# Experts moved from a stage of their own into the planned tasks of the net, and key copies read by one transfer

### What is the reference?

```python
# layer 0, per batch item: 256 tokens x 128 channels
combined = concat([nx, evidence, anchor])                  # evidence: attention over 1601 context rows
router_probs = softmax(combined @ router_W + router_b)     # 3 experts
h = silu(einsum('btc,ecr->bter', combined, e_w1) + e_b1)
expert_out = einsum('bter,erh->bteh', h, e_w2) + e_b2
routed = sum(expert_out * router_probs[..., None], axis=-2)
g = sigmoid(silu(combined @ gate_w1 + gate_b1) @ gate_w2 + gate_b2)
x = x + g * (routed @ out_w + out_b)
# layer 1: shifted-window self attention, top-16 cross attention over 1601 rows, SwiGLU
# layer 2: self attention, cross attention, GELU MLP
# layer 3: cross attention to the context
```

### What was edited?

The stage `experts` is gone. Its work becomes tasks of `plan`, one set for each batch, with a rank for batch 0 ahead of all else and one for batch 1 behind batch 0's first projection, self attention and query projection. The engines' functions for these tasks do the arithmetic of the old stage, with hidden blocks made two to a PSUM bank. `nx` and `ev` live on through the net; the experts' other tiles share space with the net's top-k and side tiles, so the first top-k scores and the first two side transfers wait for batch 1's `eadd`. The loads and the zeroing that `experts` held run in `evidence`. `load_k` reads the three copies of a group's keys in one transfer with a repeated source. The planned lengths of SP's issues are changed.

```diff
 def load_k(sp, tile, k_parts, b, g, loaded):
-    for j in range(PARTS):
-        sp.dma_start(tile[j * PARTS * D:(j + 1) * PARTS * D, :, :], k_parts[b, :, HQ * g:HQ * g + HQ, :]).then_inc(loaded, 16)
+    sp.dma_start(tile[0:ROWS_QK, :, :],
+                 k_parts[b:b + 1, :, HQ * g:HQ * g + HQ, :].broadcast_to([PARTS, PARTS * D, HQ, k_parts.shape[-1]])
+                 ).then_inc(loaded, 16)
...
+    def expert(b):
+        rank = -3000 if b == 0 else -985
+        for i in range(4):
+            free = [(("eturnC", b - 1), 0.1)] if b > 0 else []
+            add("PE", ("eh", b, i), 1.8 if i < 3 else 0.9, free, rank, ("early", ("eh", b, i)))
+            add("ACT", ("esilu", b, i), 1.0 if i < 3 else 0.5, [(("eh", b, i), 0.2)] + ([(("esilu", b, i - 1), 0)] if i > 0 else []),
+                rank, None, [("eh", b, i)])
+        add("POOL", ("ebias", b), 6.4, [(("ebias", b - 1), 0)] if b > 0 else [], rank)
+        for qt in range(QT):
+            add("PE", ("ey", b, qt), 1.4, [(("esilu", b, 2), 0.15)], rank, ("early", ("ey", b, qt)))
+            add("DVE", ("eroute", b, qt), 1.2, [(("ey", b, qt), 0.2), (("ebias", b), 0.15)], rank, None, [("ey", b, qt)])
...
+        add("DVE", ("eadd", b), 1.0, [(("eout", b), 0.2), (("etanh", b), 0.15)], rank, None, [("eout", b)])
...
-        add("SP", ("store", b, t), 0.3, [(("lo", b, t), 0.15)] + ([(("vadd", b, t), 0.15)] if both else []), rank)
+        add("SP", ("store", b, t), 2.6 if both else 1.5, [(("lo", b, t), 0.15)] + ([(("vadd", b, t), 0.15)] if both else []), rank)
...
-            add("SP", ("vload", l, a), 0.06, keys + passed, base - 4)
-            add("SP", ("vrest", l, a), 0.12, keys + ([last] if a > 0 else []), base - 4)
+            add("SP", ("vload", l, a), 0.5, keys + passed, base - 4)
+            add("SP", ("vrest", l, a), 1.0, keys + ([last] if a > 0 else []), base - 4)
...
-                add("SP", ("kload", l, n), 0.2, freed + keys, base - 4 + g)
+                add("SP", ("kload", l, n), 0.4, freed + keys, base - 4 + g)
...
-            add("SP", ("qload", l, n), 0.06, freed + ready, base - 4 + g)
+            add("SP", ("qload", l, n), 0.4, freed + ready, base - 4 + g)
...
+                if l == "x" and i == 0 and n == 0:
+                    after = after + [(("eadd", B - 1), 0.1)]
...
-            add("SP", ("shiftD", l, n), 0.06, [(("shiftC", l, n), 0.15)], -2000)
+            add("SP", ("shiftD", l, n), 0.7, [(("shiftC", l, n), 0.15)], -2000)
...
-                after = [(("shiftD", l, n), 2.0)] if u == 0 else [(("st", l, n, u - 1), 0)]
+                after = [(("shiftD", l, n), 1.6)] if u == 0 else [(("st", l, n, u - 1), 0)]
...
-        add("SP", ("sidein", j), 0.06, begun + ([(("side", j - SIDE), 0.2)] if j >= SIDE else []), rank)
+        begun = begun + ([(("eadd", B - 1), 0.1)] if j < SIDE else [])
+        add("SP", ("sidein", j), 0.45, begun + ([(("side", j - SIDE), 0.2)] if j >= SIDE else []), rank)
...
-        add("SP", ("sidekeep", j), 0.12, [(("sidelo", j), 0.15)], rank)
+        add("SP", ("sidekeep", j), 1.1, [(("sidelo", j), 0.15)], rank)
 
     for b in range(B):
-        ready = []
+        ready = expert(b)
```

More of the change, by code:

```diff
@@ L341 @@
 SIDE = 2
+EXPERTS = 3
 SIDE_ITEMS = [(layer, b, r, min(T, LC - r)) for layer in range(3) for b in range(B) if (layer, b) != (0, 0) for r in range(0, LC, T)]
@@ L399, in plan @@
         side_of[layer, b] = j
+    def expert(b):
[9 more added lines that the diff above has]
+            add("DVE", ("eroute", b, qt), 1.2, [(("ey", b, qt), 0.2), (("ebias", b), 0.15)], rank, None, [("ey", b, qt)])
+        add("PE", ("egate", b), 0.8, [(("esilu", b, 3), 0.15)], rank, ("early", ("egate", b)))
+        add("ACT", ("etanh", b), 0.5, [(("egate", b), 0.2)], rank, None, [("egate", b)])
+        add("PE", ("eturn", b), 0.45, [(("eroute", b, qt), 0.15) for qt in range(QT)], rank, ("early", ("eturn", b)))
+        free = [(("eout", b - 1), 0.1)] if b > 0 else []
+        add("ACT", ("eturnC", b), 0.4, [(("eturn", b), 0.2)] + free, rank, None, [("eturn", b)])
+        add("PE", ("eout", b), 0.9, [(("eturnC", b), 0.15)], rank, ("early", ("eout", b)))
+        add("DVE", ("eadd", b), 1.0, [(("eout", b), 0.2), (("etanh", b), 0.15)], rank, None, [("eout", b)])
+        if b > 0:
+            add("POOL", ("eones", b), 0.3, [(("eadd", b), 0.15)], rank)
+        return [(("eadd", b), 0.1)]
     def small(b, t, after):
@@ L432, in small @@
             add("PE", ("projv", b, t), 0.8, ready, rank, (one, ("projv", b, t)))
-            add("DVE", ("vadd", b, t), 0.5, [(("projv", b, t), 0.2)], rank, None, [("projv", b, t)])
-        add("SP", ("store", b, t), 0.3, [(("lo", b, t), 0.15)] + ([(("vadd", b, t), 0.15)] if both else []), rank)
+            ones = [(("eones", b), 0.1)] if b > 0 and t == 0 else []
+            add("DVE", ("vadd", b, t), 0.5, [(("projv", b, t), 0.2)] + ones, rank, None, [("projv", b, t)])
+        add("SP", ("store", b, t), 2.6 if both else 1.5, [(("lo", b, t), 0.15)] + ([(("vadd", b, t), 0.15)] if both else []), rank)
         return [(("store", b, t), 2.2)]
@@ L655, in arrange, with net @@
     return order, slot, before, end
-def net(nc, X, gates, columns, w, cols, rows, v_rows, shared, store, dram_of, x_out, weights_ready):
+def net(nc, X, gates, columns, w, cols, rows, v_rows, shared, store, dram_of, x_out, weights_ready, nx, ev, route_probs, b2_rows,
+        b2_ready, expert_cols):
     lanes = {lane: Steps(lane) for lane in LANES}
@@ L688, in net @@
         probs = sb("probs", [128, P_RING, HQ * T])
-        below = sb("below", [128, 3, BANK], BF16)
-        rest = sb("rest", [128, 2, LC])
+        NB = 2 * EXPERTS + 1
+        space = sb("space", [128, 3 * BANK // 2 + 2 * LC])
+        below = space[:, 0:3 * BANK // 2].bitcast(BF16).rearrange("p (k n) -> p k n", n=BANK)
+        rest = space[:, 3 * BANK // 2:].rearrange("p (k n) -> p k n", n=LC)
+        expert_hidden = [space[:, b * NB * T:(b + 1) * NB * T].rearrange("p (k n) -> p k n", n=T) for b in range(B)]
+        term = space[:, B * NB * T:B * NB * T + (EXPERTS - 1) * C].rearrange("p (k n) -> p k n", n=C)
         top_a, top_b = sb("top_a", [128, 2, HQ * QT, 8]), sb("top_b", [128, 2, HQ * QT, 8])
@@ L707, in net @@
         inverse = [sb(f"inverse{b}", [128, QT]) for b in range(B)]
-        side_in = [sb(f"side_in{i}", [128, T]) for i in range(SIDE)]
         side_rows = [sb(f"side_rows{i}", [128, QT, VW]) for i in range(SIDE)]
-        side_value = [sb(f"side_value{i}", [128, T]) for i in range(SIDE)]
-        side_parts = [sb(f"side_parts{i}", [128, PARTS, T], BF16) for i in range(SIDE)]
+        side_space = sb("side_space", [128, SIDE * (2 * T + PARTS * T // 2)])
+        side_in = [side_space[:, i * T:(i + 1) * T] for i in range(SIDE)]
+        side_value = [side_space[:, (SIDE + i) * T:(SIDE + i + 1) * T] for i in range(SIDE)]
+        side_parts = [side_space[:, 2 * SIDE * T + i * PARTS * T // 2:2 * SIDE * T + (i + 1) * PARTS * T // 2].bitcast(BF16)
+                      .rearrange("p (k n) -> p k n", k=PARTS) for i in range(SIDE)]
+        tanh = [side_space[:, b * T:(b + 1) * T] for b in range(B)]
+        routed = [side_space[:, (B + b) * T:(B + b + 1) * T].rearrange("p (q n) -> p q n", q=QT) for b in range(B)]
+        routed_t = side_space[:, 2 * B * T:(2 * B + 1) * T]
+        mixed_bias = side_space[:, (2 * B + 1) * T:(2 * B + 3) * T].rearrange("p (k n) -> p k n", n=C)
         spare = [tile.rearrange("p k n -> p (k n)") for tile in store["spare"]]
@@ L751, in net @@
         out_stored = sem("out_stored")
+        hidden_made, hidden_ready, y_made, routed_step, expert_taken = (
+            sem(name) for name in ("hidden_made", "hidden_ready", "y_made", "routed_step", "expert_taken"))
+        gate_made, tanh_ready, bias_part, bias_mixed = (
+            sem(name) for name in ("gate_made", "tanh_ready", "bias_part", "bias_mixed"))
+        routed_turned, routed_copied, expert_made, product_ready, x_begun, expert_ones = (
+            sem(name) for name in ("routed_turned", "routed_copied", "expert_made", "product_ready", "x_begun", "expert_ones"))
         def bank(*taker):
@@ L891, in _ @@
                 pool.memset(power[:, :], -0.5).then_inc(set_once, 1)
-                for i, tile in enumerate(v_made + [t[:, :, :] for t in side_rows]):
+                for i, tile in enumerate(v_made[0:1] + [t[:, :, :] for t in side_rows]):
                     pool.memset(v_ones(tile), 1.0).then_inc(set_once, 1)
@@ L948, in side_low, with expert_bias, expert_columns @@
                                        ).then_inc(side_split, 1)
-                does = {"split": split_shift, "root": root, "lo": low_parts, "sidel": side_leave, "sidelo": side_low}
+                def expert_bias(b):
+                    if b == 0:
+                        pool.wait_ge(*b2_ready)
+                    for t in range(b * QT, (b + 1) * QT):
+                        first = t * (2 * EXPERTS - 1)
```

(157 more changed lines are left out.)

180 lines of the change are left out of this document (16 added, 164 removed).

### What does the profiler show before the change?

One profiled execution on the slowest core, in us unless ns is written; L12 is line 12 of the kernel. 1 busy time (PEld: TensorE's weight loads), 2 busy tenths in 40 slices (PEclk: granted clock), 3 DMA queues, 4 the chain that ended last, 5 costly groups with the idle time before them and its releaser, 6 DMA issues.

```text
span 1036.6 us, 27071 instructions; the slowest of 8 cores (1023.5 to 1036.6 us)
## 1 busy us (share of the span) xinstructions
PE 818.4 (79%) x11064; PEld 477.0 (46%) x11064; DVE 760.4 (73%) x1217; ACT 659.9 (64%) x1260; POOL 155.5 (15%) x408
## 2 busy tenths in 40 slices
PE   6559863735776768787776789997999999999997
PEld 4337652413433334333342333464555666566664
DVE  6735123588997989999997997757577688698870
ACT  4132222412676768787753689874777798788897
POOL 3200342213332423200001000001000000000000
PEclk9569875856798989999988899999999899999999
DMA  8578014253235252312103022313132234223200
GB/s 198 117 168 213 14 40 138 67 92 75 67 73 104 69 117 66 91 31 49 37 1 92 3 71 44 79 38 93 39 96 63 66 69 100 48 63 75 56 4 7
DMA packets 73696, 75.92 MB, mean 73 GB/s; under 512 B 10201, under 2 KB 65815, under 8 KB 71447
## 3 DMA queue, kind: packets, MB, share of 16 engines
q1 hardware_dynamic: 73574, 74.20, 30.8%
HBM read 50.20 MB, written 23.86 MB: 71 GB/s over the span
## 4 chain that ended last, share of the span: by engine, by line
PE 43%; DVE 16%; ACT 10%; issue 8%; DMA 5%; SPq 2%; POOL 2%; DVEq 0%; ACTq 0%; POOLq 0%
PE net_psum L1022 13%; PE net_psum L975 12%; PE net_psum L995 9%; ACT net_probs L1148 7%; DVE net_rest L1240 5%; DVE net_top_a L1236 5%; DVE net_top_b L1256 3%; PE net_psum L1003 2%; ACT net_below L1135 2%; DMA net_side_in<-ctx_turned 2%; DVE net_stat_s L1250 1%; PE net_psum L1097 1%; PE net_psum L1106 1%; DMA net_side_in<-ctx_normed 1%; PE net_psum L1033 1%
## 5 line engine op out<-in xcount | busy, mean ns | idle before, releaser
L1148 ACT ACTIVATE net_probs<-net_psum,net_exp_bias_plain 128x512 f32<-128x512 f32 (+1 forms) x464 | 284.2, 689 | 56.0 <-PE net_psum L995 54.0
L1250 DVE TENSOR_REDUCE net_partial<-net_psum 128x1 f32<-128x512 f32 (+1 forms) x416 | 252.4, 662 | 51.9 <-PE net_psum L975 51.1
L975 PE MATMUL net_psum<-ks_cross,qs_cross 128*32 128x512 bf16 (+3 forms) x2304 | 222.5, 340 | 49.4 <-DVE net_rest L1240 38.5
L995 PE MATMUL net_psum<-qs_cross,ks_cross 128*32 128x256 bf16 (+1 forms) x3680 | 229.6, 274 | 20.7 <-ACT net_probs L1148 13.7
L1022 PE MATMUL net_psum<-net_probs,net_values_x 128*32 128x256 f32 (+1 forms) x2496 | 172.2, 390 | 14.2 <-ACT net_probs L1148 11.6
L995 PEld LDWEIGHTS net_psum<-qs_cross,ks_cross 128*32 128x32 bf16 (+1 forms) x3680 | 127.1, 97 | 100.9 <-ACT net_probs L1148 36.9
L1148 ACT ACTIVATE net_probs<-net_psum,net_exp_bias_topk 128x512 f32<-128x512 f32 (+1 forms) x208 | 134.8, 687 | 37.0 <-PE net_psum L1003 36.1
L1135 ACT ACTIVATE net_below<-net_psum 128x512 bf16<-128x512 f32 (+1 forms) x208 | 116.6, 598 | 27.9 <-PE net_psum L995 27.6
L1236 DVE MAX8 net_top_a<-net_psum 128x8 f32<-128x1601 f32 x64 | 116.5, 1821 | 19.8 <-PE net_psum L975 19.6
L975 PEld LDWEIGHTS net_psum<-ks_cross,qs_cross 128*32 128x32 bf16 (+1 forms) x2304 | 76.0, 97 | 115.3 <-DVE net_rest L1240 43.3
L1256 DVE MAX8 net_top_b<-net_rest 128x8 f32<-128x1601 f32 x64 | 116.9, 1826 | 1.7
(11 more groups left out here) (261 smaller groups left out, 903.4 us busy)
## 6 DMA issues: line engine op xcount, KB each, us to landing
ks_cross<-k_cross SPq DMA_DIRECT2D x72, 300.2 KB
k_cross<-net_side_parts SPq DMA_DIRECT2D x30, 192.0 KB
net_values_x<-v_cross SPq DMA_DIRECT2D x12, 432.0 KB, 3.7
v_cross<-net_side_rows SPq DMA_DIRECT2D x30, 144.0 KB
qs_cross<-q_parts SPq DMA_DIRECT2D x24, 150.0 KB, 7.0
q_parts<-w_mod_sb SPq DMA_DIRECT2D x15, 192.0 KB, 2.2
q_parts<-w_first_sb SPq DMA_DIRECT2D x15, 192.0 KB, 2.3
ks_self<-k_self SPq DMA_DIRECT2D x48, 48.0 KB
```

Of the source, the lines that this page charges most:

```text
L975: last = pe.matmul(out[s0:s1, at:at + c1 - c0], qs[l][g][0:ROWS_ALL, h, qt * 128 + s0:qt * 128 + s1], ks[l][g][0:ROWS_ALL, h, c0:c1], star ...
L995: last = pe.matmul(bank("st", l, n, u)[s0:s1, i * width:(i + 1) * width], ks[l][g][0:ROWS_ALL, h, c * 128 + s0:c * 128 + s1], qs[l][g][0:R ...
L1148: act.activation(probs[0:p, slot["probs", l, n, c][0], q0:q0 + BANK], bank("st", l, n, u)[0:p, :], ACT.Exp, bias=exp_bias["topk" if kind = ...
L1250: dve.tensor_reduce(out, psum[:, first_bank, 0:k * width].rearrange("p (k n) -> p k n", k=k), AX.X, ALU.max, negate=True).then_inc(s_free[ ...
```

### What were the times without the change?

| what | value |
|---|---|
| time, median of 3 runs | 1037.25 us (1036.92 to 1040.96) |
| the profiled execution: its time, its span on the slowest core | 1038.44 us, 1036.6 us |
| busy share of the span: PE, DVE, ACT, POOL | 79%, 73%, 64%, 15% |
| transfers: keys of the cross attentions | 72 of 300.2 KB |
| transfers: keys of the self attentions | 48 of 48.0 KB |

### Faster or slower?

The kernel now needs 5.7% more time.

The changed kernel took 1098.49 us in the median (1094.6 to 1100.94, 4 runs) against 1037.09 us before (4 runs): a ratio of 1.0568, 95% interval 1.0537 to 1.0598. It is 61 us slower.

What follows compares the result with a forecast made beforehand. The prediction took latency to bound the kernel where the change acts, and DVE the top-k stretch; about 11 us at the front, 3 from stores, 3 from issues and 4 to 6 from competition made 22: 1037 - 22 = 1015 us (997 to 1031).

Steps and rivals of the forecast that it cites:

- The key copies: Loads of a group's keys: three issues of 1.27 us together become one, about 3 us gained over four groups.
- The front: Up to batch 0's first turn: no wait for batch 1's experts, so it comes near 139.5 us, some 11 us earlier.
- batch 1's stores: Ahead of batch 0's first key load: stores of about 2.8 us no longer stand before it.
- the merged issues: SP's key loads: three issues for one group's keys become one, about 3 us gained over four groups.
- less competition: Batch 0's self attention: less competition there gives perhaps 4 to 6 us more.
- the forecast sum: Start of the top-k stretch: about 22 us earlier, a shift that reaches the end, giving 1015 us.
- The way to a slower kernel: Top-k stretch: batch 1's late DVE work cancels half the gain, idle 21 us doubles: 1047 us; slower by over 0.5%: 0.09.

### Why was the prediction wrong?

The prediction was 1015 us (997 to 1031) with 0.84 for faster; the kernel took 1098.49 us.

**The key copies.** The prediction counted the one transfer as three issues that become one, about 3 us gained over four groups, and gave its landing no cost. This is the step that failed, and it is the main cause of the outcome. The issue did shrink, from 1.27 to 0.77 us for a group of self keys (about 2 us over four groups), but the source is now read as 3 copies of 24 rows, and the transfer's outermost dimension became the repeat of three. Behind a key load three of its packets were under way at a time, 0.19 of the 16 DMA engines were busy, and 80 GB/s flowed. Where three transfers of 24 rows each fetch the copies, eleven or twelve packets were under way, 0.74 of the engines were busy, and 157 GB/s flowed (with a query load in the same window). What SP issued behind a key load then waited, up to 15.59 us in the chain that ended last, where the longest wait for a transfer before was 9.85 us. With three transfers put back and all else as changed, the kernel took 1028.85 us; with the one transfer as the only change to the kernel before, 1106.96 us; with one transfer whose outermost dimension is the 24 rows, 1024.85 us. So the form of that one access pattern costs about 70 us.

The Trainium skill, page "DMA: Bandwidth & Descriptors", section "Why a DMA increments its semaphore by 16 and not by 1", says that a transfer is split over the largest number of engines up to 16 that divides the slowest dimension of both sides; by that section of the Trainium skill an estimate is 3 engines for a source of 3 and a destination of 72, and 12 for 24 rows on both sides. The trace agrees, with three key packets under way at a time and a share of 0.19 (3/16 is 0.19), and with eleven or twelve for 24 rows (a share of 0.75, or 12/16, in a window with no other load). The section "Rules for kernel authors" of the same page of the Trainium skill names a leading repeat of c copies as a pattern that holds the transfer to at most c engines.

**Where the 70 us went.** The same points in four kernels, from the slowest core's traces (us):

| kernel | first expert matmul | first turn of batch 0 | first top-k search | last top-k search | end of span |
|---|---|---|---|---|---|
| before | 115.55 | 150.08 | 211.6 | 615.3 | 1036.6 |
| as changed | 128.77 | 151.98 | 220.9 | 638.1 | 1095.8 |
| changed, three transfers | 117.41 | 138.96 | 206.5 | 604.8 | 1027.5 |
| changed, one transfer with rows outermost | 116.81 | 141.38 | 201.0 | 595.3 | 1016.2 |

The last row is of an execution of 1017.98 us, the shortest of its kernel. Against the kernel with three transfers, the changed one loses 11.4 us before the first expert matmul (the loads queued in `evidence`), 14.4 by the first top-k search, 33.3 by the last one, and 68.3 by the end of the span. The largest part, 35 us, falls after the top-k stretch, where four waits of 11.45 to 15.59 us for `values_x`, the values of the cross attentions, stand in the chain. The new orders put none of this there: the kernel with three transfers has the same orders.

**The front.** The first turn of batch 0 was forecast near 139.5 us, 11 us earlier. With three transfers it came at 138.96 us, with one transfer and rows outermost at 141.38, and with three transfers and the old planned lengths at 142.05, so this term was right or up to 3 us too large; in the kernel as changed it came at 151.98, since the queued loads ate it.

**From there to the top-k stretch.** The prediction added about 3 us because batch 1's stores would no longer stand ahead of batch 0's first key load, about 3 us for the merged issues, and 4 to 6 us for less competition; with the front's 11 us that made 22 in all. With three transfers, where the issues are not merged, the first top-k search came only 5.0 us earlier; with one transfer and rows outermost 10.6 us. So this sum was wrong too. The stores had cost little: with them out of the way, SP waited 2.5 us for batch 0's own store to land, and its next load went out 2.5 us behind that store, where before it was 2.9. Less competition brought nothing either: with three transfers the lead was 11.2 us at the issue of the first self keys (152.87 against 164.11) and 6.5 at the output projection of batch 0's self attention (185.22 against 191.68); with rows outermost it was 9.7 and 9.0. A part of the loss is that batch 1's late work meets batch 0's self attention in SP's queue. ACT's and SP's timelines of the changed kernel with three transfers show one such meeting (start, length, instruction):

```profile
165.84 0.27 ACT L1249 ACTIVATE net_shift_rows_s<-net_psum 24x128 bf16<-24x128 bf16 x1 [1.22 <-PE net_psum L1057]
...
170.77 0.27 ACT L1249 ACTIVATE net_shift_rows_s<-net_psum 24x128 bf16<-24x128 bf16 x1 [0.36 <-DMA qs_self<-net_shift_rows_s]
```

```profile
165.46 1.54 SPq L896 DMA_DIRECT2D q_parts<-w_first_sb  x3
167.05 0.55 SPq L899 DMA_DIRECT2D k_self<-w_first_sb  x1
167.64 0.54 SPq L902 DMA_DIRECT2D v_self<-w_first_sb  x1
168.22 1.48 SPq L890 DMA_DIRECT2D qs_self<-net_shift_rows_s  x2
170.92 1.28 SPq L333 DMA_DIRECT2D ks_self<-k_self  x3
172.30 0.32 SPq L884 DMA_DIRECT2D qs_self<-q_parts  x1
172.66 0.73 SPq L890 DMA_DIRECT2D qs_self<-net_shift_rows_s  x1
```

Batch 0's second shift rows were ready at 166.11 us and went out at 168.22, behind batch 1's stores; the fourth were ready at 171.04 and went out at 172.66, behind key and query loads. These two delays are 2.1 and 1.6 us. Before, the third and fourth were held there too, by 1.2 us (ready at 177.83, out at 179.03) and about 0.6, so the meeting explains some 2 us more than before. The rest of the shortfall is not taken apart.

**In the range, but not by the sum.** With the key loads wide again, the kernel lies inside the forecast range (1028.85 us with three transfers, 1024.85 with rows outermost). That is owed to the width of the range: the forecast sum wanted the top-k stretch 22 us earlier, and it came 5.0 and 10.6 us earlier.

**The way to a slower kernel.** The prediction named batch 1's DVE work pushed into the top-k stretch and a longer idle time there, 1047 us. In the kernel as changed DVE's idle time in 260 us of top-k did grow, from 21 to 30 us, but not by the orders: with the same orders and three transfers DVE is busy 239.40 of the 260 us from 205 us on, as before (238.96 of 260). A slower landing had no place among the named ways.

### What carries over to other kernels?

Merging transfers saves issue time, but look at the dimension that ends up outermost: a repeat of three there took the key loads from 157 to 80 GB/s and cost about 70 us, and with the 24 rows outermost the same merge cost nothing that shows. That form lays the key rows in a tile in another order, and a kernel that keeps it must lay its query rows alike, which no run here tried. Where the landing time of a new transfer decides what waits behind it, price the landing and not only the issue. A start gained by moving one batch's work out of a stage need not reach the next stage whole: here batch 0's first turn came 8.7 to 11.1 us earlier and the top-k stretch 5.0 to 10.6 us.

### What did the runs show of the hardware that was not expected?

The narrow transfer was half as fast as the wide ones, not a quarter: 80 against 157 GB/s at shares of 0.19 and 0.74, so each busy engine moved about twice as much (80/0.19 against 157/0.74, 421 and 212). The packet records say the same: a key row of 12808 bytes took 0.48 us in the median where three were under way at a time, and 0.95 us in the kernel before, where it was eleven or twelve. An estimate from these figures gives 24 rows in turn on each of three engines, 11.5 us, against 6 on each of twelve, 5.7 us. Why a packet takes longer among twelve is not shown.

SP's issues were also long where they stood behind loads still under way: 10.73 us for one load of weights and 3.99 us for a load of 36.6 KB, where the same issues took 0.36 and, in the median, 0.500 us before. That is not special to the narrow form: with three key transfers, three issues of 64 KB rows behind the first key and weight loads took 15.54 us together.
